# A new order of the work ahead of the first FFN slot, on every engine

### What does this kernel compute?

```python
x = x + L0(relu(layernorm(x)), adj)          # x: 128 graphs x 64 nodes x 256
x = x + L1(relu(layernorm(x)), adj)

def L0(x, adj, attn_w, attn_b, W1, b1, W2, b2, g1, beta1, g2, beta2):   # 3 layers
    mask = adj + eye(64) > 0
    for l in range(3):
        si, sj = x @ attn_w[l, :256], x @ attn_w[l, 256:]
        scores = leaky_relu(si[:, :, None] + sj[:, None, :] + attn_b[l], 0.2)
        attn = softmax(where(mask, scores, -inf))
        h = layernorm(x + attn @ x) * g1[l] + beta1[l]
        ff = gelu(h @ W1[l] + b1[l]) @ W2[l] + b2[l]     # W1: 256 x 1024
        x = layernorm(h + ff) * g2[l] + beta2[l]
    return x

def L1(x, graph, weights, bias):
    out = x + einsum('bni,doi->bno', x, weights)
    return out + take(bias, graph).sum(axis=2)
```

### What was edited?

In slots -3 to -1 each engine gets an order of its own. On DVE, the mask of unit 0 stays in slot -3, those of units 1 and 2 go to slot -1 (steps 4 and 7); the statistics of groups 1 and 2 go to slot -2 step 2 and slot -1 step 3; the split of W1 of layer 0 goes behind unit 0's scores, its two chunks apart; that of W2 goes to the end of slot -1; half of unit 1's dots and its scores and sums go to later steps. On ACT the inputs of units 1 and 2 are entered later in their slots (behind unit 0's exponential and behind h_hi). GpSimd takes the normalisation of the first mix ahead of unit 1's diagonal, and adds beta1 and b2 later. TensorE computes b1's sums in slot -2 step 3 (layer 0), slot -1 step 1 (layer 1), and slot 0 step 1 (layer 2, in the first FFN, in another PSUM buffer); the wait for them goes from the first FFN product to the second.

```diff
--- before.py
+++ after.py
@@ -224,7 +224,7 @@
 
         ps_t = psum("ps_t", [P, ROWS])
 
-        ps_b1 = (ps_f[0][:, 0, :], ps_f[1][:, 0, :], ps_h[1][:, :])
+        ps_b1 = (ps_f[0][:, 0, :], ps_f[1][:, 0, :], ps_f[0][:, 1, :])
 
 
         ps_counts = (ps_h[1][0:LO + LABELS, :], ps_a[0][0:LO + LABELS, :, :].rearrange("p s d -> p (s d)"))
@@ -336,6 +336,11 @@
 
 
         W1_SLOTS, W2_SLOTS, LAST_MAP_SLOT = {0: 1, 4: 2}, {2: 1, 6: 2}, 8
+
+        MEASURE_STEP = {j: (j, 7) for j in MEASURED_IN}
+        MEASURE_STEP[-BEFORE], MEASURE_STEP[1 - BEFORE] = (1 - BEFORE, 2), (2 - BEFORE, 3)
+        MASK_AT = {(-3, 5): Unit(0), (-1, 4): Unit(1), (-1, 7): Unit(2)}
+        MEASURED_AT = {step: MEASURED_IN[j] for j, step in MEASURE_STEP.items()}
 
         def program(body):
 
@@ -486,25 +491,30 @@
                 pool.wait_ge(done, value)
                 nc.gpsimd.tensor_tensor(shift[:, ln, :], neg_mean[:, ln, :], rstd[:, ln, :], ALU.mult).then_inc(done, 1)
 
-            def body(j):
-                a2, v, now, w, s, e = (Unit(j + i) for i in (-2, -1, 0, 1, 2, 3))
+            def enter(e):
                 if e.starts():
                     n = e.group()
                     pool.wait_ge(in_var, n * 2 + 2)
 
                     wait(pool, in_ready, (n - 1) * R)
                     scale_and_shift(LN_IN[e.group() % 2], in_rstd, n * 2 + 1)
-                if j == -1:
-
-                    pool.wait_ge(rows_in, 16 * 5)
-                    nc.gpsimd.tensor_tensor(c1_r[:, :, :], c1_r[:, :, :], b2_r[:, :, :], ALU.add).then_inc(c1_ready, 1)
-                    pool.wait_ge(c1_ready, 1)
+
+            def spread_sums(s):
                 if s.there():
 
                     pool.wait_ge(dots_ready, s.done(2 * R, 2 * R))
                     wait(pool, spread, s.done(1))
                     nc.gpsimd.tensor_tensor(diag[:, :, :], delta[:, :].unsqueeze(1).to_broadcast([P, R, N]),
                                             s_ij[:, s.j % 2, 1, :].unsqueeze(2).to_broadcast([P, R, N]), ALU.mult).then_inc(diag_ready, 1)
+
+            def body(j):
+                a2, v, now, w, s, e = (Unit(j + i) for i in (-2, -1, 0, 1, 2, 3))
+                if j not in (-2, -1):
+                    enter(e)
+                if j != -1:
+                    spread_sums(s)
+                if j == -2:
+                    enter(e)
                 if v.ends():
 
                     g = v.group()
@@ -519,6 +529,10 @@
 
                     pool.wait_ge(u_var, w.done(2, 2))
                     scale_and_shift(LN_U, u_rstd, w.done(2, 1))
+                if j == -1:
+                    spread_sums(s)
+                    enter(e)
+                    pool.wait_ge(rows_in, 16 * 5)
                 if w.there():
                     pool.wait_ge(h_ready, w.done(R, R))
                     wait(pool, y_ready, upto(v, 2))
@@ -527,6 +541,11 @@
                 if v.there():
                     pool.wait_ge(y_var, v.done(2, 2))
                     scale_and_shift(LN_Y, y_rstd, v.done(2, 1))
+                if j == -1:
+
+                    pool.wait_ge(rows_in, 16 * 5)
+                    nc.gpsimd.tensor_tensor(c1_r[:, :, :], c1_r[:, :, :], b2_r[:, :, :], ALU.add).then_inc(c1_ready, 1)
+                    pool.wait_ge(c1_ready, 1)
                 if w.there():
                     pool.wait_ge(hg_ready, w.done(R, R))
                     for r in range(R):
@@ -577,6 +596,16 @@
                     rows = slice(first, first + LABELS)
                     nc.scalar.activation(to[rows, :], lab_f[rows, :], ACT.Copy, scale=SL).then_inc(wl_hi_ready, 1)
 
+            def enter(e, i):
+                if e.starts():
+
+                    n = e.group()
+                    act.wait_ge(in_rstd, n * 2 + 2)
+                    wait(act, mixed, X_FREED[e.j] * 2)
+                    for r in HALVES[i]:
+                        nc.scalar.activation(xs[X_OF[e.j]][:, r, :], x_in[e.group() % 2][:, r, :], ACT.Relu, bias=shift[:, LN_IN[e.group() % 2], r:r + 1],
+                                             scale=rstd[:, LN_IN[e.group() % 2], r:r + 1]).then_inc(in_ready, 1)
+
             def body(j):
                 a3, a2, v, now, w, s, e = (Unit(j + i) for i in (-3, -2, -1, 0, 1, 2, 3))
                 for c in range(C):
@@ -619,6 +648,9 @@
                         wait(act, ht_in, w.done(32))
                         act.wait_ge(h_ready, w.done(R, R))
                         nc.scalar.activation(h_hi[:, :, :], h[:, :, :], ACT.Copy, scale=SA).then_inc(h_hi_ready, 1)
+                    if c == 4 and j == -1:
+                        for i in range(2):
+                            enter(e, i)
                     if c == 4 and s.there():
 
                         act.wait_ge(shift_ready, s.done(1, 1))
@@ -633,14 +665,10 @@
                         for r in range(R):
                             nc.scalar.activation(xn[:, r, :], y[:, r, :], ACT.Identity, bias=shift[:, LN_Y, r:r + 1],
                                                  scale=rstd[:, LN_Y, r:r + 1]).then_inc(xn_ready, 1)
-                    if c in (1, 2) and e.starts():
-
-                        n = e.group()
-                        act.wait_ge(in_rstd, n * 2 + 2)
-                        wait(act, mixed, X_FREED[e.j] * 2)
-                        for r in HALVES[c - 1]:
-                            nc.scalar.activation(xs[X_OF[e.j]][:, r, :], x_in[e.group() % 2][:, r, :], ACT.Relu, bias=shift[:, LN_IN[e.group() % 2], r:r + 1],
-                                                 scale=rstd[:, LN_IN[e.group() % 2], r:r + 1]).then_inc(in_ready, 1)
+                    if c in (1, 2) and j not in (-2, -1):
+                        enter(e, c - 1)
+                    if c in (5, 6) and j == -2:
+                        enter(e, c - 5)
                     if c == (2 if now.there() else 6) and a2.ends():
 
                         g = a2.group()
@@ -732,13 +760,13 @@
                 for c in range(C):
                     if c == 0 and j == -2:
                         dve.wait_ge(attn_in, 16 * 2)
-                    if c in (0, 1) and s.there():
-
+                    if s.there() and (c in (0, 1) and (j, c) != (-1, 1) or (j, c) == (-1, 3)):
+                        i_half = min(c, 1)
                         if s.p == 0:
-                            dve.wait_ge(in_ready, s.group() * R + R // 2 * (c + 1))
+                            dve.wait_ge(in_ready, s.group() * R + R // 2 * (i_half + 1))
                         else:
-                            dve.wait_ge(x_ready, s.previous().done(R, R // 2 * (c + 1)))
-                        for r in HALVES[c]:
+                            dve.wait_ge(x_ready, s.previous().done(R, R // 2 * (i_half + 1)))
+                        for r in HALVES[i_half]:
                             for i in range(2):
 
                                 wait(dve, dots_ready, s.done(2 * R, 2 * r + i - 1))
@@ -767,7 +795,7 @@
                             nc.vector.scalar_tensor_tensor(out=y[:, 2 * i:2 * i + 2, :], in0=ps_f[i][:, :, :], scalar=1.0 / (SA * SW),
                                                            in1=hb[v.j % 2][:, 2 * i:2 * i + 2, :], op0=ALU.mult,
                                                            op1=ALU.add).then_inc(y_ready, 1)
-                    if c == 3 and s.there():
+                    if c == (6 if j == -1 else 3) and s.there():
 
                         dve.wait_ge(spread, s.done(1, 1))
                         dve.wait_ge(off_ready, s.group() + 1)
@@ -809,7 +837,7 @@
                         for l in range(LABELS // 4) if c == 5 else range(LABELS // 4, LABELS // 2):
                             one = nc.vector.tensor_scalar(onehot[:, l, :], adjt_h[:, :], labels[:, l:l + 1], None, ALU.is_equal)
                         one.then_inc(onehot_ready, 1)
-                    if c == 6 and s.there():
+                    if c == (7 if j == -1 else 6) and s.there():
 
                         dve.wait_ge(exp_ready, s.done(2, 2))
                         nc.vector.tensor_reduce(row_sum[:, :], expd[:, :, :], AX_X, ALU.add).then_inc(sum_ready, 1)
@@ -818,14 +846,14 @@
                         dve.wait_ge(inv_ready, s.done(1, 1))
                         nc.vector.tensor_tensor(expd[:, :, :], expd[:, :, :], inv_sum[:, :].unsqueeze(2).to_broadcast([P, R, P]),
                                                 ALU.mult).then_inc(normed, 1)
-                    if c == 5 and e.starts():
-
-                        n = e.group()
+                    if MASK_AT.get((j, c), Unit(-1)).starts() if j < 0 else c == 5 and e.starts():
+
+                        n = MASK_AT[j, c].group() if j < 0 else e.group()
                         dve.wait_ge(adj_loaded, n * 16 + 16)
                         nc.vector.tensor_tensor(adj_f[:, :, :], adj_in[:, :, :], delta[:, :].unsqueeze(1).to_broadcast([P, R, N]),
                                                 ALU.add).then_inc(adj_f_ready, 1)
                         dve.wait_ge(adj_f_ready, n + 1)
```

(25 more changed lines are left out.)

### What did one profiled run look like?

How to read it: one execution, slowest core, us unless ns; L and a number is a source line. 1 busy time by engine, 2 the same in 40 slices (tenths; PEclk the granted TensorE clock), 3 DMA queues, 4 the chain that set the end, 5 groups by cost and what they waited for, 6 DMA issues and landing times.

```text
span 1409.6 us, 25037 instructions
## 1 busy us (share of the span) xinstructions
PE 1299.6 (92%) x8496; PEld 888.1 (63%) x8496; DVE 1172.4 (83%) x3352; ACT 990.1 (70%) x1613; POOL 883.2 (63%) x1157
## 2 busy tenths in 40 slices
PE   5899999998989999899998989999898999999894
PEld 4566666665656766576675657667565666776562
DVE  5788988889888988888979888898989879788563
ACT  3576877866777677768776776777678677767642
POOL 2455775766576657765775776577567666657742
PEclk9999999999999999999999999999999999999997
DMA  8121211212132223220312222022222112202223
GB/s 269 20 60 31 35 46 30 50 39 68 35 68 65 53 46 71 47 57 16 70 48 46 64 54 57 17 61 75 45 57 45 43 27 38 38 16 53 53 70 80
DMA packets 177487, 76.25 MB, mean 54 GB/s; under 512 B 145968, under 2 KB 173648, under 8 KB 177360
## 3 DMA queue, kind: packets, MB, share of 16 engines
q1 hardware_dynamic: 177360, 74.66, 23.2%
HBM read 32.69 MB, written 8.39 MB: 29 GB/s over the span
## 4 chain that ended last, share of the span: by engine, by line
PE 46%; DVE 22%; ACT 14%; issue 7%; POOL 7%; DMA 2%; SPq 0%; ACTq 0%; DVEq 0%; POOLq 0%
PE ps_f L927 17%; PE ps_h L914 17%; DVE dots_junk L745 4%; DVE act_lo L861 4%; PE ps_a L970 3%; PE ps_a L992 3%; DVE stage L810 3%; ACT ps_h L597 3%; ACT y L634 2%; DVE stats L718 2%; PE ps_a L1007 2%; PE ps_t L953 2%; POOL rstd L485 2%; DVE stats L759 2%; ACT h_hi L621 1%
## 5 line engine op out<-in xcount | busy, mean ns | idle before, releaser
L914 PE MATMUL ps_h<-ht,w_hi 128*128 128x512 f16 x1536 | 459.2, 381 | 40.1 <-DVE act_lo L861 34.9
L597 ACT ACTIVATE ps_h<-ps_h,b_f 128x512 f32<-128x512 f32 x384 | 253.1, 659 | 286.7 <-PE ps_h L914 286.0
L927 PE MATMUL ps_f<-w_hi,act_hi 128*128 128x256 f16 x1536 | 419.5, 273 | 10.4 <-DVE y L767 10.4
L927 PE MATMUL ps_f<-w_hi,act_lo 128*128 128x256 f16 x1536 | 419.1, 273 | 0.0
L927 PE MATMUL ps_f<-w_lo,act_hi 128*128 128x256 f16 x1536 | 419.1, 273 | 0.0
L861 DVE SCALAR_TENSOR_TENSOR act_lo<-ps_h,act_hi 128x512 f16<-128x512 f32 x384 | 262.2, 685 | 88.6 <-ACT act_hi L601 84.7
L914 PE MATMUL ps_h<-ht,w_lo 128*128 128x512 f16 x768 | 292.1, 380 | 0.0
L526 POOL TENSOR_TENSOR hb<-h,g_r 128x256 f32<-128x256 f32 x192 | 156.0, 844 | 196.4 <-ACT h L615 196.4
L485 POOL TENSOR_TENSOR rstd<-var,half 128x4 f32<-128x4 f32 x128 | 172.1, 1344 | 135.4 <-DVE neg_mean L728 135.4
L914 PEld LDWEIGHTS ps_h<-ht,w_hi 128*128 128x128 f16 x1536 | 146.1, 98 | 152.4 <-DVE act_lo L861 46.8
L601 ACT ACTIVATE act_hi<-ps_h 128x512 f16<-128x512 f32 x384 | 229.3, 597 | 12.2
(11 more groups left out here) (99 smaller groups left out, 1950.1 us busy)
## 6 DMA issues: line engine op xcount, KB each, us to landing
x_in<-in_x SPq DMA_DIRECT2D x16, 512.0 KB, 4.2
stage<-in_x SPq DMA_DIRECT2D x16, 512.0 KB, 4.5
out<-stage SPq DMA_DIRECT2D x32, 256.0 KB, 2.2
stage<-in_w SPq DMA_DIRECT2D x6, 1024.0 KB, 9.1
adjt_in<-in_adj_t SPq DMA_DIRECT2D x32, 128.0 KB, 4.2
adj_in<-in_adj SPq DMA_DIRECT2D x16, 128.0 KB, 2.7
attn_r<-in_attn_w SPq DMA_DIRECT2D x1, 768.0 KB, 5.1
ht<-h_hi SPq DMA_TRANSPOSE x48, 3.2
```

Of the source, the lines that this page charges most:

```text
L597: nc.scalar.activation(held[:, :], held[:, :], ACT.Gelu, bias=b1_f[:, now.p, c:c + 1], scale=1.0 / (SA * SW)).then_inc(act_ready, 1)
L914: mm = nc.tensor.matmul(ps_h[(v.j * C + c) % HELD][:, :], a[:, v.p, k, c * P:(c + 1) * P], ht[v.j % 2][:, b, :, k, :], start=(k == 0 and n ...
L927: mm = nc.tensor.matmul(ps_f[r // 2][:, r % 2, :], a[:, c % RING, r * P:(r + 1) * P], b[:, v.p, c, :], start=(c == 0 and r % 2 == 0 and n ...
```

### How fast was the old version?

| | before |
|---|---|
| time, median of 3 | 1408.85 us (1407.24 to 1411.49) |
| the profiled execution: time, span | 1411.37 us, 1409.6 us |
| granted TensorE clock, mean | 0.991 |
| PE busy | 1299.6 us (92%) |
| DVE busy | 1172.4 us (83%) |
| ACT busy | 990.1 us (70%) |
| POOL busy | 883.2 us (63%) |
| chain that ended last | PE 46%; DVE 22%; ACT 14%; issue 7%; POOL 7%; DMA 2% |

### What was expected?

Ahead of the first FFN no engine is full: one unit's chain and what precedes its links in each engine's order bound the kernel. Gain 12.2 - 3.5 - 1 = 7.7 us, forecast 1401.3 us, between 1396 and 1406.5.

### Faster or slower?

New time over old: 0.9955, so close to no change.

| | before | after |
|---|---|---|
| time, median | 1409.90 us (1407.04 to 1411.71, 6 runs) | 1403.18 us (1402.23 to 1405.19, 6 runs) |
| ratio to before | | 0.9955 (95% interval 0.9944 to 0.9967) |
| the profiled execution: time, span | 1411.37, 1409.6 us | 1402.73, 1400.7 us |
| granted TensorE clock, mean | 0.991 | 0.985 |
| PE, DVE busy | 1299.6, 1172.4 us | 1302.3, 1170.7 us |

The kernel is 0.45% faster, 6.3 us of 1409.9 by the ratio. The spans of the two profiled executions lie 8.9 us apart, which is more than the 6.7 us between the medians; the traces are used here for where the time goes, the medians for how much.

The account below looks back on a forecast made before the run.

Parts of the forecast that it names:

- the dots start 8.8 us and the turn of the softmax 8.7 us earlier: Ahead of the first FFN: unit 0's dots start near 10.8 us instead of 19.65, the turn near 22.5 instead of 31.18.
- the shorter stretch between mix and h gives 1.5 us: Behind the mix, DVE takes only half of unit 1's dots before the statistics: about 1.5 us gained.
- the third sums, gone from in front of h_lo, 2 us: The third set of b1's sums, which ended at 47.50 us in front of h_lo, leaves: about 2 us gained.
- The first product was forecast near 40: The first FFN's first product, at 52.22 us before, starts near 40: 12.2 us gained.
- slot 0 gives back 3.5 us for the sums and 1 us for DVE's heap: In slot 0, TensorE's third sums cost 3.5 us, up to 6.6 if still slow; DVE, with w2_lo, adds perhaps 1 us.
- the shift reaches the end rigidly, 7.7 us: From slot 0 to the kernel's end: the net gain of 7.7 us is carried through unchanged.

### Why was the prediction right in its sign and range, and where it was wrong?

The main cause of the outcome: the first FFN starts 13.0 us earlier (39.22 instead of 52.22 us), because on DVE and on TensorE alike nothing that the first unit does not need stands ahead of its dots and its spread any more (the spread is the matmul that lays out the dots for the scores, the turn the transpose of the softmax). 4.4 of these 13.0 us go back inside slot 0, the time from the first FFN's first product to the second's, where two chains are longer by about the same amount: TensorE's b1 sums with a slow product behind them (4.4 us), and the work that DVE took over (4.0 us). In the traces 1.8 us more have gone by slot 43. With DVE's split of W1 put back alone the kernel took 1410.5 us, with TensorE's first two sets of sums put back alone 1409.7 us, against 1410.0 before, measured beside them, and 1403.2 with the change. In neither median is any of the gain left, though the first product still came 4.2 and 6.1 us earlier than before: slot 0 was about 4 us longer in both (25.6 and 26.3 us, against 21.8), so that 0.3 and 1.6 us were left at slot 1. With the sums put back, four of ten times (1406.1 to 1406.6 us) lie below all twenty of the kernel before that were measured beside them, so that there the loss of the last 1.6 us is not sure.

The steps, one by one:

- That the dots start 8.8 us and the turn of the softmax 8.7 us earlier. Right: 9.49 and 9.41 us. The dots started even before ScalarE had all the rows (10.16 against 10.74 us), since half of them are enough.
- That the shorter stretch between mix and h gives 1.5 us, and the third sums, gone from in front of h_lo, 2 us. Right: ScalarE's h starts 10.73 us earlier where the mix starts 9.41 earlier (1.3), and h_lo starts 12.96 earlier where h_hi starts 10.73 earlier (2.2). The first product was forecast near 40 and came at 39.22.
- That slot 0 gives back 3.5 us for the sums and 1 us for DVE's heap (the work in its stream between the first product and the statistics of unit 1's mix), added up. The pace of the sums was right (3.46 us). That the total was right too, 4.43 us where 4.5 was forecast, is luck: the step that failed is the adding of the two, since they run side by side and the longer one decides. With the third layer's sums left out the slot kept 25.82 of its 26.21 us; with the split of W2 moved ahead instead, slot 1 came 0.34 us earlier, all of it from the clock; with both, 2.72 us. DVE's heap was mis-sized too. From the first product to the statistics of unit 1's mix it took 12.5 us instead of 7.1: 5.3 us more, not 1. Of these 2.35 are the split of W2; the others are mainly the end of unit 1's softmax and a mask, which ended at 43.0 us, 3.8 behind the first product, where before they had ended at 52.1, just ahead of it. DVE's chain had 1.1 us to spare before the change (its shift was ready at 63.6 us, h started at 64.7), so that it costs the slot 4.0 us, as the kernel without the sums shows.
- The 0.94 us on top of the sums is the clock, which the forecast had not at all. TensorE did nothing but the sums for 3.46 us, then the granted clock was 0.50, the 1.2 GHz level, and the six matmuls behind took 2.27 us instead of 1.33. That the sums alone bring this on is not shown. Of four kernels with the sums in slot 0 it fell behind them in two, the change itself and the one with the first sums put back, and not in the two with a split of DVE moved. With the sums left out it fell near 52.7 us as well, after 3.4 us without work for TensorE, where it cost nothing, as DVE held the slot.
- That the shift reaches the end rigidly, 7.7 us. Wrong in size: 6.3 us by the ratio, 6.7 by the medians. Of the 1.9 us by which 1403.2 lies above the forecast 1401.3, about 1 comes from the start of the sum, as the kernel before had 1409.9 us as the median of six executions and 1408.85 as that of the first three; the rest is the shift. (1408.85 less 7.7 is 1401.15, and not quite the 1401.3 that was written.) In the trace the lead, by which the turn of a unit's softmax starts earlier than in the kernel before, falls from 8.56 us in slot 11 to 7.19 in slot 19 and 6.74 in slot 43. Where it falls, TensorE waits for DVE and is busy for only part of the time. It is so in the kernel before too: the longest of these waits in that part of the trace is 3.38 us there, 3.40 with the change and 3.36 or 3.37 in the six kernels with a part put back, moved or left out. What differs is the clock behind the wait, which was at the low level for 3.4 us with the change and stayed at 1.00 in the trace of the kernel before. The stretches of after, then of before (stretch, PE busy, clock, DMA share, GB/s), and the longest wait in each:

```profile
384.00:390.00 6.00, 4.35 (x14) 0.72 0.54 101
...
500.00:506.00 6.00, 4.77 (x14) 0.72 0.92 208
998.00:1004.00 6.00, 3.96 (x12) 0.72 0.77 176
...
385.04 0.76 PE L945 MATMUL ps_h<-ht,w_hi 128*128 128x512 f16 x2 [3.40 <-DVE act_lo L889]
```

```profile
392.00:398.00 6.00, 3.10 (x14) 1.00 0.59 110
...
508.00:514.00 6.00, 4.00 (x21) 1.00 0.92 201
1005.00:1011.00 6.00, 2.90 (x13) 1.00 0.75 178
...
393.28 0.60 PE L914 MATMUL ps_h<-ht,w_hi 128*128 128x512 f16 x2 [3.38 <-DVE act_lo L861]
```

Those six have such a stretch at the low clock between 382 and 400 us too. Where it lasts 6.8 us the lead falls by about 2 us from one slot to the next: 1.65 to -0.33 with the W1 split put back, 1.55 to -0.40 with the first sums put back, 10.06 to 7.93 with the third sums ahead of the FFN, 9.82 to 7.82 and 11.46 to 9.41 with the W2 split moved; where it lasts 3.4 us, 8.26 to 7.95 (the change itself) and 9.68 to 9.48 (third sums left out). So this loss goes with the low clock, and not with how early the kernel is or how long it waits. Why the trace of the kernel before keeps its clock there stays open. It is one execution, with a mean granted clock of 0.991, where twenty others of the same kernel had 0.982 to 0.992, so that the loss may be one between executions and not one of the change. That the lead of 6.74 us in slot 43 agrees with the 6.7 us of the medians shows little: the spans of the same two executions lie 8.9 us apart.

The Trainium skill, "TensorE: Matmul & The Clock Gate", section "What's actually happening", says that the slow state is the default and that activity releases it. The trace agrees: the first product of slot 0 is slow in every kernel (2.74 us for six matmuls in after, 1.29 to 1.33 later). In the kernel with the third sums ahead of the FFN, 6.8 us of sums straight ahead of it did not raise the clock: its first two matmuls took 1.01 us, where two such matmuls took 0.60 later.

### What carries over to other kernels?

In a start-up stage with idle engines, ask of each engine what stands ahead of the first unit's next link in its own stream, and move every such piece at once: here each of two orders alone brought the first FFN 4.2 or 6.1 us forward, both together 13.0, and as the moved work cost about 4 us in any case, one order alone gave no clear gain. Then add up, engine by engine, the work that was moved behind the gate, up to the next link that needs that engine; the price is the longest of these sums, less what that engine had to spare before, and not their total. A chain of waits shows one chain only, so a limit that it names can be taken away for nothing (0.2 us here) when another engine is a quarter of a microsecond behind it.

### What did the hardware show that was not expected?

- The set of 16 fp32 products with one column took 6.62 us at one time and 3.46 at another, as the matmuls around it ran at half or at full pace. With the third sums ahead of the FFN the clock rose at 29.0 us, inside the second set of sums, and fell again at 32.4, though TensorE had not been idle and had done nothing but sums from 28.4 to 32.2 us.
- After it the granted clock was 0.50 for about 3.4 us in after (50.8 to 54.2 us), and it stayed at 1.00 in the kernel with the split of W2 moved, where the same sums ran at the same pace 0.6 us later. The same work can so cost 1 us more or less.
- A wait of 3.4 us for DVE near 390 us stands in all eight kernels. Behind it the granted clock stayed at 1.00 in the one trace of the kernel before and was 0.50 for 3.4 us in two others and for 6.8 us in five.
- Ahead of the first rise the clock column is no guide: it shows 1.00 from 39 to 43 us in after, where the matmuls run at half pace. The durations tell.
